# Window attention on one core: V leaves PSUM in one compact copy, and GpSimd copies its four quarters into the block-diagonal buffer

## The chip, the cores and the metric

The kernel runs on 1 core of one Trainium2 chip. The metric is the device time of one launch in microseconds. A core has TensorE (PE, with its weight loads as PEld), VectorE (DVE), ScalarE (ACT), GpSimd (POOL) and SyncE (SP), each with an instruction queue of its own that runs in order; they wait for each other by semaphores. Here SP issues all the transfers of the kernel.

## The reference

The input x holds 32 images of 16 x 16 positions with 96 channels, float32. Each image is normalised by groups of 3 channels; then its rows of 16 positions are windows in which attention with 3 heads of 32 channels runs, with a relative position bias, and x is added at the end.

```python
qkv = x @ Wqkv + bqkv                      # x is the normalised input, [32, 16, 16, 96]
q, k, v = jnp.split(qkv, 3, axis=-1)       # each to [B, G, P=16, H=3, DH=32]; q times DH ** -0.5
attn = jnp.einsum('bgihd,bgjhd->bghij', q, k)
attn = jax.nn.softmax(attn + bias[None, None], axis=-1)
out = jnp.einsum('bghij,bgjhd->bgihd', attn, v).reshape(B, G, P, D)
return out @ Wm + bm

x = x + _L0_conv_ref(_gn(x), ...)          # _gn: mean and variance over each image and group of 3 channels
```

## The kernel before

The input is cut into 16 chunks of 512 tokens (two images). A chunk goes through the engines in a software pipeline over five steps: in step s, chunk s is transposed and its statistics are taken, chunk s-1 is normalised and multiplied by Wqkv, chunk s-2 has its scores and softmax, chunk s-3 its product with V, and chunk s-4 its output product and residual. There are 20 steps: four written out, twelve in a hardware loop with four steps to a turn, four written out. Each engine has a function `step` that issues its work for one step in a fixed order, so the order of the code is the order in each engine's queue. `st.has(-2)` asks whether chunk s-2 exists, `st.n(-2)` is the count that a semaphore has when its work for chunk s-2 is done.

Windows are handled in pairs (32 tokens), four pairs to a block of 128 tokens, four blocks to a chunk. For the product with V each block has a block-diagonal matrix in SBUF, `v_bd`: in the rows of pair j only the columns of pair j are filled, the rest is zero, so that one matmul per block and head serves four pairs. Four more columns hold ones, one in the rows of each pair, and give the sums of the exponentials (PPB = 4 pairs, D = 32). The buffer has two slots, used in turn.

The lines that matter here:

- ACT's step (L374 to L424): two copies of k (L383); xn, the normalisation of chunk s-1 in two instructions (L394), which waits for `norm_ready` from POOL; four copies of V of chunk s-2 out of PSUM, one for each quarter of the partitions (L405); the exponential (L412); two copies of k (L421, L423) and the scaled q (L424).
- POOL's step (L324 to L355): five small operations that make `rstd` and `shift` of chunk s out of `group_stats` (mean_sq L332, var L334, var_eps L337, rstd L341, shift L343; shift increments `norm_ready`), then a copy of x of chunk s-2 into `y_out` (L355), which increments `x_kept` and lets SP load the next x into that slot.
- PE's step (L738 on): transposes of x (L638), output product (L652), scores (L672), the second head of k (L687, waits for xn), the product with V (L705), group statistics (L720), q and k (L731), V (L736).
- DVE's step (L575 on): transposes of k (L480, L482), channel statistics (L492 to L498), residual (L512), row maximum and its subtraction (L520, L527), reciprocal (L536), `group_stats` (L544), normalised output (L551) and two transposes (L563, L572). In steps 1 and 2 it also writes the bias tables (L466), and in step 1 the ones of `v_bd` (L454).

After a copy of V, `v_ready` releases the product with V one step later and lets PE write the next V into PSUM.

Of the kernel before, what the change touches and what calls it, by code (L numbers as in the profile page):

```python
# [34 lines left out]
P = 128  # L35
PAIR = 32
# [5 lines left out]
def build_preact_window_attention(nc, x, w_qkv, b_qkv, w_m, b_m, rel_table, out):  # L42
# [22 lines left out]
    with ExitStack() as ctx:  # L65
# [31 lines left out]
        k_bd = sb("k_bd", [P, 2, PAIRS, H, PAIR])  # L97
        k2_t = sb("k2_t", [P, NB, PAIR])

        v_bd = sb("v_bd", [P, 2, NB, H, PPB * D + PPB])  # L100
        row_max = sb("row_max", [P, NB * H])
        shifted = sb("shifted", [P, NB * H, PAIR])
        expd = sb("expd", [P, NB * H, PAIR])
# [13 lines left out]
        ps_o = ps_ok[0:C, :, 0:PPB * D + PPB]  # L117
# [39 lines left out]
        k2_t_ready = sem("k2_t_ready")  # L157
        k2_copied = sem("k2_copied")
        k2_ready = sem("k2_ready")
        v_ready = sem("v_ready")  # L160
        s_done = sem("s_done")
        max_ready = sem("max_ready")
        shifted_ready = sem("shifted_ready")
# [12 lines left out]
        class Step:  # L176
# [31 lines left out]
            def y_bank(self):  # L208

                return 1 if self.at(STEPS - 1) else 0  # L210

            def n_rstd(self, d, k):

                return self.value(X_SLOTS * RSTD_STEPS, (self.s + d) * RSTD_STEPS + k)

            def uses(self, d, slots):

                return self.value(16 * X_SLOTS // slots, 16 * ((self.s + d) // slots + 1))
# [29 lines left out]
        @block.sync  # L248
        def _(sp):
            def load(st, d):  # L250
                slot = (st.s + d) % X_SLOTS
                if st.after(d - X_SLOTS):
                    sp.wait_ge(x_kept, st.n(d - X_SLOTS))
                sp.dma_start(x_in[:, slot, :].rearrange("p (b c) -> p b c", b=NB), x_dram[st.chunk(d)]).then_inc(x_loaded[slot], 16)

            def store(st, d):
                par = (st.s + d) % 2
                sp.wait_ge(y_ready, st.n(d))
                sp.dma_start(out_dram[st.chunk(d)], y_out[:, par, :].rearrange("p (b c) -> p b c", b=NB)).then_inc(y_stored[par], 16)

            load(Step(0), 0)
            sp.dma_start(w_qkv_sb[0:C, :], w_qkv).then_inc(weights_loaded, 16)
            sp.dma_start(rel_sb[:, :], rel_table).then_inc(rel_loaded, 16)
            load(Step(1), 0)
            sp.wait_ge(dve_consts, 3)
            sp.dma_start(w_qkv_sb[C:C + 1, :], b_qkv.rearrange("(a n) -> a n", a=1)).then_inc(weights_loaded, 16)
            sp.dma_start(w_m_sb[0:C, :], w_m).then_inc(weights_loaded, 16)
            sp.dma_start(w_m_sb[C:C + 1, :], b_m.rearrange("(a n) -> a n", a=1)).then_inc(weights_loaded, 16)
            for c in range(2, X_SLOTS + 1):
                load(Step(c), 0)  # L270
            with sp.Fori(1, CHUNKS // X_SLOTS - 1) as it:
                cache = {}
                for u in range(X_SLOTS):
                    st = Step(u, sp, it, cache)
                    load(st, 1)
                    store(st, -X_SLOTS)
            for c in range(CHUNKS - X_SLOTS, CHUNKS):
                if c + 1 < CHUNKS:
                    load(Step(c), 1)
                store(Step(c), -X_SLOTS)  # L280
            for c in range(CHUNKS - X_SLOTS, CHUNKS):
                store(Step(c), 0)
            for par in range(2):
                sp.wait_ge(y_stored[par], 16 * (CHUNKS // 2))

        @block.gpsimd
        def _(pool):
# [24 lines left out]
            def mask_bias():  # L312
# [8 lines left out]
                                        pattern=[[0, H], [WIN, 2], [0, WIN]], channel_multiplier=-1).then_inc(bias_masked, 1)  # L321
                pool.wait_ge(bias_masked, 2)

            def step(st):  # L324
                if st.has(0):
                    par = st.s % 2
                    neg_mean = group_stats[:, 0, :]

                    if st.after(-3):
                        pool.wait_ge(x_kept, st.n(-3))  # L330
                    pool.wait_ge(group_copied, st.n(0))
                    nc.gpsimd.tensor_tensor(mean_sq[:, :], neg_mean, neg_mean, ALU.mult).then_inc(rstd_steps, 1)  # L332
                    pool.wait_ge(rstd_steps, st.n_rstd(0, 1))
                    nc.gpsimd.tensor_tensor(var[:, :], group_stats[:, 1, :], mean_sq[:, :], ALU.subtract).then_inc(rstd_steps, 1)  # L334
                    pool.wait_ge(rstd_steps, st.n_rstd(0, 2))
                    pool.sem_inc(pool_waited, 1)
                    nc.gpsimd.tensor_scalar(var_eps[:, :], var[:, :], 0.0, EPS, ALU.max, ALU.add).then_inc(rstd_steps, 1)  # L337
                    if st.after(-2):
                        pool.wait_ge(xn_ready, st.n(-2))
                    pool.wait_ge(rstd_steps, st.n_rstd(0, 3))  # L340
                    nc.gpsimd.tensor_tensor(rstd[:, par, :], var_eps[:, :], mhalf_t[:, :], ALU.pow).then_inc(rstd_steps, 1)  # L341
                    pool.wait_ge(rstd_steps, st.n_rstd(0, 4))
                    nc.gpsimd.tensor_tensor(shift[:, par, :], neg_mean, rstd[:, par, :], ALU.mult).then_inc(norm_ready, 1)  # L343
                if st.at(0):
# [15 lines left out]
        def _(act):  # L360
            def zero_slot(par):

                nc.scalar.copy(k_bd[0:C, par, :, :, :].rearrange("c n h k -> c (n h k)"),
                               zero_t[0:C, :].broadcast_to([C, PAIRS * H * PAIR])).then_inc(act_zeroed, 1)
                nc.scalar.copy(v_bd[:, par, :, :, :].rearrange("p b h n -> p (b h n)"),
                               zero_t[:, :].broadcast_to([P, NB * H * (PPB * D + PPB)])).then_inc(act_zeroed, 1)

            act.wait_ge(dve_consts, 1)
            zero_slot(0)
# [5 lines left out]
            def step(st):  # L375
# [21 lines left out]
                if st.has(-2):  # L397
# [1 line left out]

                    act.wait_ge(k2_ready, st.n(-2))  # L400
                    if st.after(-4):
                        act.wait_ge(pv_done, st.n(-4))
                    for j in range(PPB):
                        rows = slice(j * PAIR, (j + 1) * PAIR)
                        last = nc.scalar.copy(v_bd[rows, par, :, :, j * D:(j + 1) * D], v_ps[rows])  # L405
                    last.then_inc(v_ready, 1)

                    if st.after(-3):
                        act.wait_ge(exp_t_ready, st.n(-3))
# [19 lines left out]
        def _(dve):  # L429
# [8 lines left out]
            nc.vector.tensor_copy(q_t[C:P, :, :, :].rearrange("r s n q -> r (s n) q"),  # L438
                                  ident[C:P, C:P].unsqueeze(1).broadcast_to([PAIR, 2 * PAIRS, PAIR])).then_inc(eye_ready, 1)
            nc.vector.memset(o_t[C:P, :, :], 1.0).then_inc(dve_consts, 1)  # L440

            def copy_bias():

# [6 lines left out]
            def sum_columns():  # L450

                dve.wait_ge(act_zeroed, 4)
                for j in range(PPB):
                    last = nc.vector.memset(v_bd[j * PAIR:(j + 1) * PAIR, :, :, :, PPB * D + j:PPB * D + j + 1]  # L454
                                            .rearrange("p s b h n -> p (s b h) n"), 1.0)
                last.then_inc(dve_consts, 1)

            def spread_bias(par):

# [71 lines left out]
            def reciprocals(st):  # L531
                if st.has(-3):

                    for part, b0, b1 in st.parts(-3):
                        dve.wait_ge(pv_done, st.n(-3, part))
                        nc.vector.reciprocal(o_rcp[:, b0:b1, :], ps_o[:, b0:b1, PPB * D:]).then_inc(o_rcp_ready, 1)  # L536

            def group_means(st):
                if st.has(0):
# [6 lines left out]
            def normalise(st):  # L546
                if st.has(-3):

                    for part, b0, b1 in st.parts(-3):
                        dve.wait_ge(o_rcp_ready, st.n(-3, part))  # L550
                        nc.vector.tensor_tensor(o_n[:, b0:b1, :, :], ps_o[:, b0:b1, 0:PPB * D].rearrange("c b (j d) -> c b j d", j=PPB),  # L551
                                                o_rcp[:, b0:b1, :].unsqueeze(3).broadcast_to([C, b1 - b0, PPB, D]),
                                                ALU.mult).then_inc(o_normed, 1)

# [20 lines left out]
            def step(st):  # L575
# [4 lines left out]
                if not st.drains():  # L580
# [3 lines left out]
                    group_means(st)  # L584
                    if st.at(1):
                        spread_bias(0)
                        sum_columns()
                    if st.at(2):
                        spread_bias(1)
                    normalise(st)  # L590
# [20 lines left out]
        def _(pe):  # L611
# [78 lines left out]
            def exp_v(st):  # L690
                if st.has(-3):
                    par = (st.s - 3) % 2

                    if st.at(3):
                        pe.wait_ge(dve_consts, 6)
                    if st.at(STEPS - 2):
                        keep_warm(2)
                    pe.wait_ge(v_ready, st.n(-3))
                    if st.after(-4):
                        pe.wait_ge(o_normed, st.n(-4))  # L700
                    for part, b0, b1 in st.parts(-3):
                        pe.wait_ge(exp_t_ready, st.n(-3, part))
                        for b in range(b0, b1):
                            for h in range(H):
                                last = nc.tensor.matmul(ps_o[h * D:(h + 1) * D, b, :], exp_t[:, par, b, h, :], v_bd[:, par, b, h, :],  # L705
                                                        start=True, stop=True, tile_position=(0, h * D))
                        last.then_inc(pv_done, 1)

# [16 lines left out]
            def qkv(st):  # L725
                if st.has(-1):
# [4 lines left out]
                    nc.tensor.matmul(ps_q[:, :], w_qkv_sb[:, 0:C + D], xn_t[:, par, :], start=True, stop=True).then_inc(q_done, 1)  # L731

                    if st.after(-2):
                        pe.wait_ge(v_ready, st.n(-2))
                    for b in range(NB):
                        last = nc.tensor.matmul(ps_v[:, b, :], xn_t[:, par, b * P:(b + 1) * P], w_qkv_sb[:, 2 * C - D:3 * C],  # L736
                                                start=True, stop=True)
# [46 lines left out]
```

## Time and profile before

| | |
|---|---|
| median of 3 runs | 113.14 us (113.03 to 114.87) |
| profiled execution | 113.2 us, of which its span 111.5 us |
| granted TensorE clock | 1.00 of full speed |

The span is the time from the first to the last instruction that the trace shows; what the whole execution takes beyond it lies around it. All starts below are in us from the span's start. A busy share says how long an engine worked, not whether anything waited for it: that is read from the chain of waits, which goes back from the last instruction to what released it, and from the timeline of one step.

### The profile page before, as it was taken

The page shows a single profiled execution, that of the slowest core. Times are in us where ns is not written, and L with a number is a line of the kernel's source. Part 1 is how long each engine was busy: PE and PEld are TensorE (multiplying, and loading weights), DVE is VectorE, ACT ScalarE, POOL GpSimd, SP SyncE. Part 2 cuts the span into 40 slices and gives each one's busy share as a digit, 9 for nine tenths or more (in the row PEclk, how much of TensorE's full clock was granted, in tenths as well). Part 3 has the DMA queues.
Part 4 walks back from the last instruction along what each step waited for, and adds up shares of the span by engine and source line. Part 5 has one row for each costly group of instructions (what it writes and reads, how often), then busy time and mean ns, then how long its engine had stood idle before and what let it go on. Part 6 is the DMA issues. An engine that isn't in the chain of part 4 may idle for free.

```text
span 111.5 us, 4023 instructions
## 1 busy us (share of the span) xinstructions
PE 98.2 (88%) x1434; PEld 78.1 (70%) x1434; DVE 96.1 (86%) x276; ACT 97.9 (88%) x199; POOL 37.5 (34%) x111
## 2 busy tenths in 40 slices
PE   2998795898999999999999999999999998997880
PEld 2875544777777877878787777777787776775670
DVE  5852899699999999999999999999999999688960
ACT  7994799999999999999999999999999999999200
POOL 6742717060515142433324151506070705100000
PEclk9999999999999999999999999999999999999999
DMA  2630000203222132314050505050413102200034
GB/s 75 165 96 0 0 6 0 71 3 79 74 71 76 47 100 58 83 22 119 5 137 0 141 0 141 0 136 5 112 29 90 51 0 71 53 23 0 18 88 115
DMA packets 17191, 6.57 MB, mean 59 GB/s; under 512 B 17084, under 2 KB 17181, under 8 KB 17181
## 3 DMA queue, kind: packets, MB, share of 16 engines
q1 hardware_dynamic: 17180, 6.44, 21.9%
q8 instruction: 6, 0.10, 0.3%
q14 instruction: 5, 0.03, 0.1%
HBM read 3.30 MB, written 3.15 MB: 58 GB/s over the span
## 4 chain that ended last, share of the span: by engine, by line
ACT 65%; issue 17%; PE 6%; POOL 3%; DMA 2%; DVE 2%; ACTq 1%; POOLq 0%; DVEq 0%
ACT v_bd L405 23%; ACT xn_t L394 15%; ACT k_bd L423 8%; ACT expd L412 7%; ACT q_t L424 6%; ACT k_bd L383 5%; DMA x_in<-in_x_dram 2%; ACT k_bd L421 2%; PE ps_q L616 2%; POOL rstd L341 1%; PE ps_y L652 1%; PE ps_y L720 1%; POOL mean_sq L332 1%; PE ps_x L652 1%; PE ps_x L638 1%
## 5 line engine op out<-in xcount | busy, mean ns | idle before, releaser
L405 ACT COPY v_bd<-ps_v 32x384 f32<-32x384 f32 x64 | 29.9, 466 | 0.6
L736 PEld LDWEIGHTS ps_v<-w_qkv_sb,xn_t 128*128 128x128 f32 x128 | 16.7, 191 | 7.8 <-ACT v_bd L405 5.1
L332 POOL TENSOR_TENSOR mean_sq<-group_stats 96x2 f32<-96x2 f32 x16 | 4.5, 284 | 45.6 <-DVE group_stats L544 45.6
L672 PE MATMUL ps_s<-k_bd,q_t 128*32 128x96 f32 x496 | 13.6, 248 | 6.2 <-ACT k_bd L383 5.4
L731 PE MATMUL ps_q<-xn_t,w_qkv_sb 128*128 128x512 f32 x32 | 18.0, 644 | 0.0
L705 PE MATMUL ps_ok<-v_bd,exp_t 128*32 128x132 f32 x384 | 17.6, 278 | 0.4 <-DVE exp_t L563 0.4
L652 PE MATMUL ps_y<-w_m_sb,o_t 128*128 128x96 f32 x120 | 17.0, 284 | 0.5 <-DVE o_t L572 0.4
L652 PEld LDWEIGHTS ps_y<-w_m_sb,o_t 128*128 128x128 f32 x120 | 14.5, 191 | 4.0 <-DVE o_t L572 3.8
L687 PE MATMUL ps_ok<-xn_t,w_qkv_sb 128*32 128x512 f32 x32 | 16.7, 604 | 0.5 <-ACT xn_t L394 0.4
L394 ACT ACTIVATE xn_t<-ps_x,shift,rstd 96x256 f32<-96x256 f32 x32 | 16.2, 556 | 0.9 <-POOL shift L343 0.5
L736 PE MATMUL ps_v<-w_qkv_sb,xn_t 128*128 128x128 f32 x128 | 16.9, 275 | 0.0
L672 PEld LDWEIGHTS ps_s<-k_bd,q_t 128*32 128x32 f32 x496 | 10.5, 109 | 8.7 <-issue 7.7
L705 PEld LDWEIGHTS ps_ok<-v_bd,exp_t 128*32 128x32 f32 x384 | 13.7, 109 | 0.7 <-issue 0.6
L492 DVE BATCH_NORM_STATS2 chan_parts<-ps_x 96x6 f32<-96x256 f32 x32 | 12.1, 419 | 1.5 <-PE ps_x L638 1.1
L341 POOL TENSOR_TENSOR rstd<-var_eps,mhalf_t 96x2 f32<-96x2 f32 x16 | 11.5, 717 | 1.5 <-POOL var_eps L337 0.3
L551 DVE TENSOR_TENSOR o_n<-ps_ok,o_rcp 96x512 f32<-96x512 f32 (+1 forms) x17 | 11.0, 654 | 0.2
L572 DVE STREAM_TRANSPOSE o_t<-o_n 96x512 f32<-96x512 f32 (+1 forms) x17 | 10.8, 640 | 0.0
L421 ACT COPY k_bd<-ps_ok 32x512 f32<-32x512 f32 x16 | 9.3, 580 | 1.6 <-PE ps_ok L687 1.3
L638 PE MATMUL ps_x<-ident,x_in 128*96 128x128 f32 x64 | 10.5, 290 | 0.1
L482 DVE STREAM_TRANSPOSE k_bd<-ps_v 32x128 f32<-32x128 f32 x32 | 9.9, 309 | 0.7
L527 DVE TENSOR_TENSOR shifted<-ps_s,row_max 128x384 f32<-128x384 f32 (+1 forms) x16 | 8.7, 545 | 1.5
L520 DVE TENSOR_REDUCE row_max<-ps_s 128x12 f32<-128x384 f32 (+1 forms) x16 | 8.6, 538 | 1.6 <-PE ps_s L672 1.6
(60 smaller groups left out, 146.6 us busy)
## 6 DMA issues: line engine op xcount, KB each, us to landing
x_in<-in_x_dram SPq DMA_DIRECT2D x16, 192.0 KB, 2.6
out_dram<-y_out SPq DMA_DIRECT2D x16, 192.0 KB, 2.2
w_qkv_sb<-in_L_conv_Wqkv_dram SPq DMA_DIRECT2D x1, 108.0 KB
w_m_sb<-in_L_conv_Wm_dram SPq DMA_DIRECT2D x1, 36.0 KB
rel_sb<-in_L_conv_rel_table_dram SPq DMA_DIRECT2D x1, 0.6 KB
w_qkv_sb<-in_L_conv_bqkv_dram SPq DMA_DIRECT2D x1, 1.1 KB
w_m_sb<-in_L_conv_bm_dram SPq DMA_DIRECT2D x1, 0.4 KB
```

The lines of the kernel that those rows point to most:

```text
L341: nc.gpsimd.tensor_tensor(rstd[:, par, :], var_eps[:, :], mhalf_t[:, :], ALU.pow).then_inc(rstd_steps, 1)
L394: last = nc.scalar.activation(dst, src, ACT.Identity, bias=shift[:, par, i:i + 1], scale=rstd[:, par, i:i + 1])
L405: last = nc.scalar.copy(v_bd[rows, par, :, :, j * D:(j + 1) * D], v_ps[rows])
L421: nc.scalar.copy(k_bd[D:2 * D, par, :, 1, :], ps_k1.rearrange("d (n k) -> d n k", k=PAIR)).then_inc(k1_ready, 1)
L492: last = nc.vector.bn_stats(chan_parts[:, i, :], x_banks[st.s % 2][0:C, i * IMG:(i + 1) * IMG])
L638: last = nc.tensor.transpose(ps_x[st.s % 2][0:C, b, :], x_in[:, slot, b * C:(b + 1) * C], ident[:, :])
L652: last = nc.tensor.matmul(y_ps[st.y_bank()][:, b * C:(b + 1) * C], o[:, b, :], w_m_sb[:, :], start=True, stop=True)
L672: last = nc.tensor.matmul(pair_s.rearrange("q h k -> q (h k)"), q_t[:, par, n, :], k_bd[:, par, n, :, :].rearrange("r h k -> r (h k)"), st ...
L687: nc.tensor.matmul(ps_k1, w_qkv_sb[:, C + D:C + 2 * D], xn_t[:, par, :], start=True, stop=True, tile_position=(0, C)).then_inc(k1_done, 1)
L705: last = nc.tensor.matmul(ps_o[h * D:(h + 1) * D, b, :], exp_t[:, par, b, h, :], v_bd[:, par, b, h, :], start=True, stop=True, tile_positi ...
L731: nc.tensor.matmul(ps_q[:, :], w_qkv_sb[:, 0:C + D], xn_t[:, par, :], start=True, stop=True).then_inc(q_done, 1)
L736: last = nc.tensor.matmul(ps_v[:, b, :], xn_t[:, par, b * P:(b + 1) * P], w_qkv_sb[:, 2 * C - D:3 * C], start=True, stop=True)
```

## The change

V of chunk s-2 leaves PSUM in one ACT copy of all 128 partitions into a compact buffer `v_sb`, which has 33 columns for each block and head: 32 of V and one that holds 1.0 and is written once by DVE. POOL then copies the four quarters of the partitions of `v_sb` into `v_bd`, one after the other, each with a wait for the one before. `v_bd` now holds pair j's columns and its column of ones together, with j outermost. The semaphore `v_ready` is replaced by `v_copied` (from ACT) and `v_spread` (from POOL, four counts to a chunk). The product with V waits for `v_spread`, the V matmuls for `v_copied`. SP's loop of loads and stores is written out.

```diff
-        v_bd = sb("v_bd", [P, 2, NB, H, PPB * D + PPB])
+        v_sb = sb("v_sb", [P, 2, NB, H, D + 1])
+        v_bd = sb("v_bd", [P, 2, PPB, NB, H, D + 1])
...
-            for c in range(2, X_SLOTS + 1):
+            for c in range(2, X_SLOTS):
                 load(Step(c), 0)
-            with sp.Fori(1, CHUNKS // X_SLOTS - 1) as it:
-                cache = {}
-                for u in range(X_SLOTS):
-                    st = Step(u, sp, it, cache)
+            for s in range(3, STEPS):
+                st = Step(s)
+                if X_SLOTS <= s + 1 < CHUNKS:
                     load(st, 1)
+                if st.has(-X_SLOTS):
                     store(st, -X_SLOTS)
...
+            def spread_v(st):
+                if st.has(-2):
+                    par = st.s % 2
+
+                    if st.at(2):
+                        pool.wait_ge(act_zeroed, 4)
+                        pool.wait_ge(dve_consts, 6)
+                    if st.after(-4):
+                        pool.wait_ge(pv_done, st.n(-4))
+                    if st.after(-3) and not st.x_stays(-3):
+                        pool.wait_ge(x_kept, st.n(-3))
+                    pool.wait_ge(v_copied, st.n(-2))
+                    pool.sem_inc(pool_waited, 1)
+                    for j in range(PPB):
+                        rows = slice(j * PAIR, (j + 1) * PAIR)
+                        nc.gpsimd.tensor_copy(v_bd[rows, par, j, :, :, :].rearrange("k b h e -> k (b h e)"),
+                                              v_sb[rows, par, :, :, :].rearrange("k b h e -> k (b h e)")).then_inc(v_spread, 1)
+                        pool.wait_ge(v_spread, st.n_spread(-2, j + 1))
+                        pool.sem_inc(pool_waited, 1)
+
             def step(st):
+                spread_v(st)
                 if st.has(0):
...
                     if st.after(-4):
-                        act.wait_ge(pv_done, st.n(-4))
-                    for j in range(PPB):
-                        rows = slice(j * PAIR, (j + 1) * PAIR)
-                        last = nc.scalar.copy(v_bd[rows, par, :, :, j * D:(j + 1) * D], v_ps[rows])
-                    last.then_inc(v_ready, 1)
+                        act.wait_ge(v_spread, st.n_spread(-4, PPB))
+                    nc.scalar.copy(v_sb[:, par, :, :, 0:D], v_ps).then_inc(v_copied, 1)
...
+            nc.vector.memset(v_sb[:, :, :, :, D:D + 1].rearrange("p s b h e -> p (s b h) e"), 1.0).then_inc(dve_consts, 1)
...
-                        nc.vector.reciprocal(o_rcp[:, b0:b1, :], ps_o[:, b0:b1, PPB * D:]).then_inc(o_rcp_ready, 1)
+                        nc.vector.reciprocal(o_rcp[:, b0:b1, :], ps_o[:, b0:b1, :, D]).then_inc(o_rcp_ready, 1)
...
-                    pe.wait_ge(v_ready, st.n(-3))
+                    pe.wait_ge(v_spread, st.n_spread(-3, PPB))
...
-                                last = nc.tensor.matmul(ps_o[h * D:(h + 1) * D, b, :], exp_t[:, par, b, h, :], v_bd[:, par, b, h, :],
+                                last = nc.tensor.matmul(ps_o[h * D:(h + 1) * D, b, :, :], exp_t[:, par, b, h, :], v_bd[:, par, :, b, h, :],
...
-                        pe.wait_ge(v_ready, st.n(-2))
+                        pe.wait_ge(v_copied, st.n(-2))
```

What stands in GpSimd's queue for one step of the hardware loop before, from one y_out copy to the next (the names in brackets are the semaphores that a row waits for):

```order
L355 COPY y_out<-x_in 128x384 [waits norm_ready,y_stored1,x_loaded3]
L331 REGISTER_ALU [waits x_kept]
L332 TENSOR_TENSOR mean_sq<-group_stats 96x2 [waits group_copied]
L333 REGISTER_ALU
L334 TENSOR_TENSOR var<-group_stats,mean_sq 96x2 [waits rstd_steps]
L335 REGISTER_ALU
L337 TENSOR_SCALAR var_eps<-var 96x2 [waits rstd_steps]
```

And after the change, in the same step of the loop:

```order
L376 COPY y_out<-x_in 128x384 [waits norm_ready,y_stored1,x_loaded3]
L339 COPY v_bd<-v_sb 32x396 [waits v_copied,pv_done,x_kept]
L339 COPY v_bd<-v_sb 32x396 [waits v_spread] x3
L352 REGISTER_ALU [waits v_spread,x_kept]
L353 TENSOR_TENSOR mean_sq<-group_stats 96x2 [waits group_copied]
L354 REGISTER_ALU
L355 TENSOR_TENSOR var<-group_stats,mean_sq 96x2 [waits rstd_steps]
```

The four copies stand between the y_out copy and mean_sq; the statistics of chunk s come behind the spread of chunk s-2.

ACT's queue in one step of the loop before, from xn to the exponential and on:

```order
L394 ACTIVATE xn_t<-ps_x,shift,rstd 96x256 [waits v_done,norm_ready]
L394 ACTIVATE xn_t<-ps_x,shift,rstd 96x256
L405 COPY v_bd<-ps_v 32x12x32 [waits pv_done,k2_ready]
L405 COPY v_bd<-ps_v 32x12x32 x3
L412 ACTIVATE expd<-shifted 128x384 [waits shifted_ready,exp_t_ready]
```

And after:

```order
L415 ACTIVATE xn_t<-ps_x,shift,rstd 96x256 [waits v_done,norm_ready]
L415 ACTIVATE xn_t<-ps_x,shift,rstd 96x256
L423 REGISTER_ALU [waits k2_ready]
L424 COPY v_sb<-ps_v 128x12x32 [waits v_spread]
L430 ACTIVATE expd<-shifted 128x384 [waits shifted_ready,exp_t_ready]
```

One copy of 128 partitions stands where four copies of 32 stood, still behind xn.

## Rows read from the trace of the kernel before

**Rows 1.** The page, part 1: busy us (share of the span) xinstructions of each engine.
```profile
PE 98.2 (88%) x1434; PEld 78.1 (70%) x1434; DVE 96.1 (86%) x276; ACT 97.9 (88%) x199; POOL 37.5 (34%) x111
```

**Rows 2.** The page, part 4: the chain that ended last, by engine and by line.
```profile
ACT 65%; issue 17%; PE 6%; POOL 3%; DMA 2%; DVE 2%; ACTq 1%; POOLq 0%; DVEq 0%
ACT v_bd L405 23%; ACT xn_t L394 15%; ACT k_bd L423 8%; ACT expd L412 7%; ACT q_t L424 6%; ACT k_bd L383 5%; DMA x_in<-in_x_dram 2%; ACT k_bd L421 2%; PE ps_q L616 2%; POOL rstd L341 1%; PE ps_y L652 1%; PE ps_y L720 1%; POOL mean_sq L332 1%; PE ps_x L652 1%; PE ps_x L638 1%
```

**Rows 3.** Windows of one period: us; busy us (xinstructions) by engine; clock; DMA share; GB/s.
```profile
55.63:61.45 5.82, 5.59 (x91) 4.53 (x86) 5.56 (x17) 5.64 (x14) 2.02 (x6) 1.00 0.25 68
```

**Rows 4.** Timeline, ACT in one step: start us, us, engine line op out<-in xcount.
```profile
60.44 1.01 ACT L394 ACTIVATE xn_t<-ps_x,shift,rstd 96x256 f32<-96x256 f32 x2
61.35 1.90 ACT L405 COPY v_bd<-ps_v 32x384 f32<-32x384 f32 x4
63.28 0.52 ACT L412 ACTIVATE expd<-shifted 128x384 f32<-128x384 f32 x1
...
65.64 0.60 ACT L383 COPY k_bd<-k_t 32x128 f32<-32x128 f32 x2
66.26 1.01 ACT L394 ACTIVATE xn_t<-ps_x,shift,rstd 96x256 f32<-96x256 f32 x2
```

**Rows 5.** Timeline, the statistics chain on POOL (in brackets: idle before, releaser).
```profile
57.30 0.10 DVE L544 TENSOR_REDUCE group_stats<-ps_y 96x4 f32<-96x8 f32 x1
...
57.49 0.19 POOL L332 TENSOR_TENSOR mean_sq<-group_stats 96x2 f32<-96x2 f32 x1 [3.10 <-DVE group_stats L544]
57.76 0.19 POOL L334 TENSOR_TENSOR var<-group_stats,mean_sq 96x2 f32<-96x2 f32 x1
...
58.14 0.22 POOL L337 TENSOR_SCALAR var_eps<-var 96x2 f32<-96x2 f32 x1 [0.19 <-POOL var L334]
58.45 0.72 POOL L341 TENSOR_TENSOR rstd<-var_eps,mhalf_t 96x2 f32<-96x2 f32 x1
...
59.24 0.19 POOL L343 TENSOR_TENSOR shift<-group_stats,rstd 96x2 f32<-96x2 f32 x1
...
59.70 0.51 POOL L355 COPY y_out<-x_in 128x384 f32<-128x384 f32 x1 [0.26 <-POOL shift L343]
```

**Rows 6.** By line: duration ns min/median/max, first and last start us, forms.
```profile
L355 POOL COPY y_out<-x_in x14: 502/507/508, 19.3 to 94.6; 128x384 f32<-128x384 f32 x14
...
L332 POOL TENSOR_TENSOR mean_sq<-group_stats x16: 192/192/959, 6.5 to 92.4; 96x2 f32<-96x2 f32 x16
```

**Rows 7.** Groups by line, two memsets of POOL: busy us, mean ns, idle before.
```profile
L291 POOL MEMSET rel_hot<- 49x512 f32 x1 | 0.5, 523 | 0.0
...
L289 POOL MEMSET ident<- 128x128 f32 x1 | 0.2, 205 | 0.3 <-POOLq L773 0.3
```

**Rows 8.** Timeline, steps 1 and 2: shift, xn, and DVE's bias table.
```profile
13.62 0.19 POOL L343 TENSOR_TENSOR shift<-group_stats,rstd 96x2 f32<-96x2 f32 x1
...
13.85 1.01 ACT L394 ACTIVATE xn_t<-ps_x,shift,rstd 96x256 f32<-96x256 f32 x2 [0.17 <-POOL shift L343]
...
16.27 0.96 DVE L466 COPY k_bd<-k_bd 32x1536 f32<-32x1536 f32 x1
16.31 0.96 POOL L332 TENSOR_TENSOR mean_sq<-group_stats 96x2 f32<-96x2 f32 x1 [2.50 <-DVE group_stats L544]
```

**Rows 9.** Timeline, the last xn and the drain.
```profile
95.39 1.01 ACT L394 ACTIVATE xn_t<-ps_x,shift,rstd 96x256 f32<-96x256 f32 x2
...
101.21 1.92 ACT L405 COPY v_bd<-ps_v 32x384 f32<-32x384 f32 x4
...
104.27 1.10 PE L705 MATMUL ps_ok<-v_bd,exp_t 128*32 128x132 f32 x24 [0.43 <-DVE exp_t L563]
```

**Rows 10.** Timeline, DVE's channel statistics in the steady loop.
```profile
61.09 0.16 DVE L495 TENSOR_TENSOR chan_sq<-chan_parts 96x4 f32<-96x4 f32 x1
```

**Rows 11.** The page, part 6 (KB each, us to landing), and PE's transposes of x.
```profile
x_in<-in_x_dram SPq DMA_DIRECT2D x16, 192.0 KB, 2.6
...
58.72 0.60 PE L638 MATMUL ps_x<-ident,x_in 128*96 128x128 f32 x4
```

More of the change, by code:

```diff
@@ L116, in build_preact_window_attention @@
         ps_y = ps("ps_y", [P, 512])
-        ps_o = ps_ok[0:C, :, 0:PPB * D + PPB]
+        ps_o = ps_ok[0:C, :, 0:PPB * (D + 1)].rearrange("c b (j e) -> c b j e", e=D + 1)
         ps_k1 = ps_ok[C:P, NB // 2:NB, :].rearrange("d b t -> d (b t)")
@@ L159, in build_preact_window_attention @@
         k2_ready = sem("k2_ready")
-        v_ready = sem("v_ready")
+        v_copied = sem("v_copied")
+        v_spread = sem("v_spread")
         s_done = sem("s_done")
@@ L210, in y_bank, with n_spread, uses @@
                 return 1 if self.at(STEPS - 1) else 0
+            def n_spread(self, d, k):
+                return self.value(X_SLOTS * PPB, (self.s + d) * PPB + k)
             def n_rstd(self, d, k):
                 return self.value(X_SLOTS * RSTD_STEPS, (self.s + d) * RSTD_STEPS + k)
-            def uses(self, d, slots):
-                return self.value(16 * X_SLOTS // slots, 16 * ((self.s + d) // slots + 1))
+            def uses(self, d, slots, parts=1):
+                return self.value(16 * parts * X_SLOTS // slots, 16 * parts * ((self.s + d) // slots + 1))
             def chunk(self, d):
@@ L268, in _ @@
             sp.dma_start(w_m_sb[C:C + 1, :], b_m.rearrange("(a n) -> a n", a=1)).then_inc(weights_loaded, 16)
-            for c in range(2, X_SLOTS + 1):
+            for c in range(2, X_SLOTS):
                 load(Step(c), 0)
-            with sp.Fori(1, CHUNKS // X_SLOTS - 1) as it:
-                cache = {}
-                for u in range(X_SLOTS):
-                    st = Step(u, sp, it, cache)
+            for s in range(3, STEPS):
+                st = Step(s)
+                if X_SLOTS <= s + 1 < CHUNKS:
                     load(st, 1)
+                if st.has(-X_SLOTS):
                     store(st, -X_SLOTS)
[L277 to L282, printed above, removed]
             for par in range(2):
@@ L364, in zero_slot @@
                                zero_t[0:C, :].broadcast_to([C, PAIRS * H * PAIR])).then_inc(act_zeroed, 1)
-                nc.scalar.copy(v_bd[:, par, :, :, :].rearrange("p b h n -> p (b h n)"),
-                               zero_t[:, :].broadcast_to([P, NB * H * (PPB * D + PPB)])).then_inc(act_zeroed, 1)
+                nc.scalar.copy(v_bd[:, par, :, :, :, :].rearrange("p j b h e -> p (j b h e)"),
+                               zero_t[:, :].broadcast_to([P, PPB * NB * H * (D + 1)])).then_inc(act_zeroed, 1)
             act.wait_ge(dve_consts, 1)
@@ L448, in copy_bias @@
                 last.then_inc(bias_copied, 1)
[L450 to L456, printed above, removed]
             def spread_bias(par):
@@ L550, in normalise @@
                         dve.wait_ge(o_rcp_ready, st.n(-3, part))
-                        nc.vector.tensor_tensor(o_n[:, b0:b1, :, :], ps_o[:, b0:b1, 0:PPB * D].rearrange("c b (j d) -> c b j d", j=PPB),
+                        nc.vector.tensor_tensor(o_n[:, b0:b1, :, :], ps_o[:, b0:b1, :, 0:D],
                                                 o_rcp[:, b0:b1, :].unsqueeze(3).broadcast_to([C, b1 - b0, PPB, D]),
@@ L586, in step @@
                         spread_bias(0)
-                        sum_columns()
                     if st.at(2):
@@ L692, in exp_v @@
                     par = (st.s - 3) % 2
-                    if st.at(3):
-                        pe.wait_ge(dve_consts, 6)
                     if st.at(STEPS - 2):
                         keep_warm(2)
-                    pe.wait_ge(v_ready, st.n(-3))
+                    pe.wait_ge(v_spread, st.n_spread(-3, PPB))
                     if st.after(-4):
```

## The prediction

> **What bounds the kernel now.** I read the shares first. Three engines are busy for 86 to 88% of the span and GpSimd (POOL) for 34% [rows 1], so the shares alone do not say which one sets the pace. The chain of waits does: 65% of it is ScalarE (ACT), and its largest single line, with 23%, is L405, the four copies of V out of PSUM [rows 2]. The timeline of one step shows how. xn (L394) starts at 60.44 and again at 66.26, and ACT goes from one piece to the next in between: xn, four V copies in 1.90, the exponential, three more copies, two small ones, xn again [rows 4]. The loop's period is 5.82 us and is ACT's own length. The same holds from the second xn at 13.85 [rows 8] to the last at 95.39 [rows 9]: 81.54 us, which is 14 periods of 5.82.
>
> The two other things to read there are room and order. VectorE (DVE) is busy for 5.56 of the 5.82 [rows 3], so a faster ACT would soon meet DVE: at the very most 0.26 us a period can be won. POOL is busy for 2.02 of 5.82 [rows 3]. Its work is the statistics chain, five small operations from mean_sq at 57.49 to the end of shift at 59.43, which starts 0.09 after DVE has written group_stats [rows 5]. shift releases the next xn: in rows 8 it ends at 13.81 and xn starts at 13.85. In the steady loop shift ends at 59.43 and xn starts at 60.44 [rows 4, 5], so the chain has 1.01 us to spare.
>
> **What the change removes.** ACT loses three of four copies. The four take 1.90, one 0.47 [rows 4]; the new one has four times the partitions and the same 384 elements in each. The exponential on 128x384 takes 0.52 [rows 4], so I bound the copy by 0.47 and 0.52 and take 0.47, the copy's own row. ACT's length falls by 1.43 to 4.39. That is worth nothing by itself beyond the 0.26 that DVE leaves.
>
> **What it adds.** POOL gets four copies of 32x396 in each step, ahead of the statistics chain, each of the last three waiting for the one before. Nothing about them is in the trace of before, so I price them by neighbours.
> - *The copy.* POOL's copy of 128x384 takes 507 ns, 502 to 508 in all 14 [rows 6]. With 12 more elements at about 1 ns, 0.52. From below, two memsets give (523-205)/(512-128) = 0.83 ns an element [rows 7], so 205 + 268 x 0.83 = 0.43. I take 0.52, as it is the same operation between the same memories.
> - *The hand-off between two copies.* The code waits for the copy's own semaphore and then increments pool_waited. The same pair stands between var and var_eps: 0.19. A wait alone, between mean_sq and var, costs 0.08; several waits and the increment, between shift and the y_out copy, 0.26 [rows 5]. I take 0.19, and 0.08 to 0.26 for the range.
> - *Into the first copy.* 0.09 from another engine [rows 5] and 0.11 for the increment (0.19 - 0.08): 0.20. *Out of the last:* wait, increment and one more wait: 0.20.
>
> **What that does to the path.** The edit closes a ring that was not there. ACT copies V after xn; POOL spreads that V before it computes the statistics; the statistics release the next xn; and the next V copy stands behind it on ACT. What is queued behind POOL's wait for V is therefore the chain, and what waits for the chain is xn. One turn of the ring:
>
> - xn start to V copy start: 61.35 - 60.44 = 0.91 [rows 4]
> - V copy: 0.47
> - hand-off to POOL: 0.20
> - four copies: 4 x 0.52 = 2.08
> - three hand-offs between: 3 x 0.19 = 0.57
> - hand-off to mean_sq: 0.20
> - chain: 59.43 - 57.49 = 1.94 [rows 5]
> - shift to xn: 0.04 [rows 8]
>
> Sum 6.41, against 5.82. The ring is longer than ACT's 4.39 and DVE's 5.56, so it sets the period: +0.59.
>
> Period by period: 13 of the 14 cost 0.59, together 7.67. The other is step 2, the first one with a spread, where DVE writes the second bias table. There rows 8 show a price that the steady loop has not: mean_sq, 0.192 in the median [rows 6], took 0.96 from 16.31 and ended at 17.27, as DVE's copy L466 (16.27 to 17.23) ended. After the change POOL's copies run there: V is copied by 13.85 + 0.91 + 0.47 = 15.23, the POOL copies start at 15.43 and 16.14, and the second lasts until 16.66. If DVE waits for it, DVE's copy runs 16.66 to 17.62 and the third POOL copy starts at 17.62 in place of 16.85: +0.77. If DVE doesn't wait, the third starts at 17.23: +0.38; without any contention 0. I take 0.77, because in rows 8 the one that came second waited for the one under way. Step 2 costs 0.59 + 0.77 = 1.36. The ring adds 7.67 + 1.36 = 9.03.
>
> The Trainium skill has a rule on this ("SBUF — State Buffer", section "Who interferes with whom"): DVE and GpSimd share a port pair, a DVE copy in a two-port mode holds it, and whoever issues first has it for the whole instruction. The trace agrees in the one direction it shows, 0.96 for 0.192. By the rule the term is the 0.77; without it, 0.
>
> **What is hidden.** P times V (L705) waits for the spread now, but on TensorE it stands behind a product that waits for the next xn, and the spread ends 0.91 + 0.47 + 0.20 + 2.08 + 0.57 = 4.23 after xn, when the next is 6.41 away: 2.2 us of cover. The y_out copy ends about 6.37 + 0.26 + 0.51 - 6.41 = 0.73 after the next xn, and the x load that waits for it lands 2.6 later [rows 11], at 3.3 and some tenths for its issue; the transposes that need it stood at 58.72 [rows 11], 4.1 after the xn of 5.82 before 60.44. About half a us of cover is left; gone, it would cost what it overruns. SP's loop is unrolled with the same loads and stores in the same order: 0. DVE's column of ones is 24 elements per row once in place of four such memsets: 0. In the drain no chain follows the spread, so no ring turns. The last V copy starts at 101.21 and L705 at 104.27 [rows 9]; after the change 101.21 + 0.47 + 0.20 + 2.65 = 104.53, 0.26 late at most, and V's release of ACT can bring the steps before it forward by some tenths. I count 0, between -0.4 and +0.3.
>
> **Sum.** The profiled execution took 113.2 us with a span of 111.5, so 1.7 lie around it; the median of the runs is 113.14, the same within 0.1. 111.5 + 9.0 + 1.7 = 122.2 us.
>
> **Rivals.**
> 1. *The hand-offs are cheap, and it is not slower.* The place is the ring, the price a copy with its hand-off. At 0.52 + 0.19 each the ring is 6.41; it falls to 5.82 if each of the four costs 0.15 less, 0.56. With a hand-off of 0.08 throughout (five times 0.11 less) it is 5.86; with copies of 0.43 as well, 5.50, under DVE's 5.56. Then the period is between 5.56 and 5.86, and the time 113.2 - 14 x 0.26 = 109.6 to 113.2 + 14 x 0.04 + 0.8 = 114.6, about 113. For it speaks the row of 0.08; against it that the spread has the increment behind every wait, and the row with both has 0.19 each time.
> 2. *The ring is only a little too long*, 5.98 to 6.2: 115.5 to 119.5. One of the two cheap ends would do it.
> 3. *POOL and DVE meet in every step.* At a period of 6.41 DVE's small operations on the channel statistics (0.16 for chan_sq [rows 10], two more like it) come to lie beside shift, with which they did not coincide before (shift ends 59.43 [rows 5], chan_sq came over 1 us later). If shift waits for one, the ring grows by up to 0.16: 14 x 0.16 = 2.2, 124.4 us. With hand-offs of 0.26 (five times 0.07) and a V copy of 0.52 the ring is 6.81: 122.2 + 14 x 0.40 = 127.8. By the rule of the Trainium skill named above, two inputs from SBUF are enough for such a meeting; no row of before shows it in the steady loop.
> 4. *ACT's relief reaches the end*: the ring is short and DVE is all that is left, under 110.9. It needs a period of 5.66 or less.
>
> **How the numbers follow.** The forecast, 119.5 to 125.5 around 122.2, gets 0.62. Rival 1 gets 0.13, rival 2 0.12, rival 3 beyond 125.5 0.11, rival 4 0.02. Within 2% (about what a measurement of this kernel tells from no change) means 110.9 to 115.4, so same 0.13, faster 0.02, slower 0.62 + 0.12 + 0.11 = 0.85. Rivals 1 and 4 lie below 115.5 and some 0.05 above 127.5, which leaves out 0.20.
>
> **What would show it.** In the profile after: a chain of waits in which POOL's L339 holds about a third; xn starts 6.4 apart; four POOL copies near 0.52 with 0.19 between; mean_sq waiting for the spread and no longer for DVE's group_stats; ACT's xn idle before it, waiting for shift; ACT's busy time down by about 16 x 1.43 = 23 us. The prediction is wrong if xn starts stay 5.8 apart, if copies on 32 partitions take far from 0.52, or if the gaps between them are near 0.08.

## The result, and the profile after

The change makes the kernel slower by 7 to 8%: 1.084 times the time of before in the first comparison (95% interval 1.071 to 1.097), and 1.074 (1.072 to 1.076) in a second one with more executions, whose median is 121.66 us against 113.2 for the kernel before. The forecast was 122.2, with 0.85 on slower. Some executions of either kernel take 1.5 to 4.5 us longer than its shortest (three of the four behind the first median, 124.52); the ratios here and below leave out those more than 1.5% above the shortest, and what lengthens them was not settled, as their mean granted clock is below 0.99 in some and 1.00 in others. The profiled execution took 121.75 us with a span of 119.9, where before has 113.2 and 111.5.

The page of the changed kernel, part 1 (busy us, share of the span, instructions) and part 4 (the chain of waits by engine and by line):

```profile
PE 96.4 (80%) x1434; PEld 78.3 (65%) x1434; DVE 96.7 (81%) x273; ACT 75.3 (63%) x151; POOL 69.7 (58%) x175
...
POOL 36%; issue 16%; ACT 10%; DVE 5%; PE 5%; POOLq 4%; ACTq 0%; DVEq 0%
POOL v_bd L339 20%; POOL rstd L362 7%; ACT xn_t L415 6%; ACT v_sb L424 4%; POOL var_eps L358 2%; POOL shift L364 2%; POOL var L355 2%; POOL mean_sq L353 2%; PE ps_ok L713 2%; DVE o_t L583 1%; PE ps_x L662 1%; PE ps_q L739 1%; PE ps_v L744 1%; DVE o_n L562 1%; POOLq L342 1%
```

ACT gave up 22.6 us of work and POOL took on 32.2 [rows 1]. No engine is busier than 81%, and still the kernel is slower: the chain has moved from ACT with 65% [rows 2] to POOL with 36%. In the loop it runs from L339 through the statistics chain to xn and V's copy, the four members of the ring.

ACT in one step of the changed kernel, from the timeline (it answers to rows 4):

```profile
39.97 1.01 ACT L415 ACTIVATE xn_t<-ps_x,shift,rstd 96x256 f32<-96x256 f32 x2 [0.94 <-POOL shift L364]
40.88 0.46 ACT L424 COPY v_sb<-ps_v 128x384 f32<-128x384 f32 x1
41.94 0.52 ACT L430 ACTIVATE expd<-shifted 128x384 f32<-128x384 f32 x1 [0.59 <-DVE shifted L538]
...
46.37 1.01 ACT L415 ACTIVATE xn_t<-ps_x,shift,rstd 96x256 f32<-96x256 f32 x2 [0.99 <-POOL shift L364]
```

xn starts 6.40 apart where it was 5.82, and ACT now stands idle for 0.94 and 0.99 ahead of it, with POOL's shift named as what ended the wait. One V copy takes 0.46.

POOL in the same step (it answers to rows 5):

```profile
41.60 0.51 POOL L339 COPY v_bd<-v_sb 32x396 f32<-32x396 f32 x1 [0.91 <-ACT v_sb L424]
42.27 0.51 POOL L339 COPY v_bd<-v_sb 32x396 f32<-32x396 f32 x1 [0.17 <-POOL v_bd L339]
42.94 0.51 POOL L339 COPY v_bd<-v_sb 32x396 f32<-32x396 f32 x1 [0.17 <-POOL v_bd L339]
43.62 0.52 POOL L339 COPY v_bd<-v_sb 32x396 f32<-32x396 f32 x1 [0.17 <-POOL v_bd L339]
44.40 0.19 POOL L353 TENSOR_TENSOR mean_sq<-group_stats 96x2 f32<-96x2 f32 x1 [0.26 <-POOL v_bd L339]
...
46.14 0.19 POOL L364 TENSOR_TENSOR shift<-group_stats,rstd 96x2 f32<-96x2 f32 x1
```

The ring can be read off these two fences: xn at 39.97, V copied at 41.34, the first POOL copy at 41.60, the last ends at 44.14, mean_sq at 44.40, shift ends at 46.33, xn at 46.37. mean_sq waits for the fourth copy and no longer for DVE's group_stats.

The groups by wait (us in total, times, longest) show the turn of the ring as the longest waits:

```profile
POOL v_bd L339 <- ACT v_sb L424: 16.5, 16, 1.7
PEld ps_ok L697 <- ACT xn_t L415: 15.6, 15, 1.7
ACT xn_t L415 <- POOL shift L364: 14.1, 16, 1.7
```

POOL waits for V, ACT for shift, and TensorE for xn, each in nearly every step.

Step 2, where DVE's copy of the second bias table meets the spread (answers to rows 8):

```profile
16.23 0.50 POOL L339 COPY v_bd<-v_sb 32x396 f32<-32x396 f32 x1 [0.16 <-POOL v_bd L339]
16.89 1.03 POOL L339 COPY v_bd<-v_sb 32x396 f32<-32x396 f32 x1 [0.17 <-POOL v_bd L339]
...
16.34 1.21 DVE L477 COPY k_bd<-k_bd 32x1536 f32<-32x1536 f32 x1
```

Both are longer than alone: DVE's copy 1.21 for 0.96, POOL's third copy 1.03 for 0.50. POOL's third copy begins while DVE's copy runs and ends 0.37 after it, at 17.92 against 17.55.

### The profile page after: what moved, and what is told of

The parts are those of the page before. It is cut to its first block, busy times and chain, and to the rows that moved or that the text cites. A ratio compares the mean times of both kernels' runs of the same rounds, so it can differ in the third digit from the quotient of the medians.

```text
span 119.9 us, 4113 instructions
## 1 busy us (share of the span) xinstructions
PE 96.4 (80%) x1434; PEld 78.3 (65%) x1434; DVE 96.7 (81%) x273; ACT 75.3 (63%) x151; POOL 69.7 (58%) x175
## 4 chain that ended last, share of the span: by engine, by line
POOL 36%; issue 16%; ACT 10%; DVE 5%; PE 5%; POOLq 4%; ACTq 0%; DVEq 0%
POOL v_bd L339 20%; POOL rstd L362 7%; ACT xn_t L415 6%; ACT v_sb L424 4%; POOL var_eps L358 2%; POOL shift L364 2%; POOL var L355 2%; POOL mean_sq L353 2%; PE ps_ok L713 2%; DVE o_t L583 1%; PE ps_x L662 1%; PE ps_q L739 1%; PE ps_v L744 1%; DVE o_n L562 1%; POOLq L342 1%
## 5 line engine op out<-in xcount | busy, mean ns | idle before, releaser
L339 POOL COPY v_bd<-v_sb 32x396 f32<-32x396 f32 x64 | 33.2, 518 | 24.4 <-ACT v_sb L424 16.5
L662 PE MATMUL ps_y<-w_m_sb,o_t 128*128 128x96 f32 x120 | 15.9, 276 | 0.2 <-DVE o_t L583 0.2
L430 ACT ACTIVATE expd<-shifted 128x384 f32<-128x384 f32 (+1 forms) x17 | 8.5, 504 | 10.4 <-DVE shifted L538 10.4
L697 PEld LDWEIGHTS ps_ok<-xn_t,w_qkv_sb 128*32 128x32 f32 x32 | 2.2, 107 | 16.4 <-ACT xn_t L415 15.6
L441 ACT COPY k_bd<-ps_q 32x512 f32<-32x512 f32 x16 | 9.3, 580 | 5.7 <-PE ps_q L739 5.6
L404 ACT COPY k_bd<-k_t 32x128 f32<-32x128 f32 x32 | 9.4, 294 | 3.1 <-DVE k_t L491 2.8
L547 DVE RECIPROCAL o_rcp<-ps_ok 96x16 f32<-96x16 f32 (+1 forms) x17 | 4.2, 246 | 8.2 <-PE ps_ok L713 8.1
```

The costliest lines, as they stand in the source:

```text
L339: nc.gpsimd.tensor_copy(v_bd[rows, par, j, :, :, :].rearrange("k b h e -> k (b h e)"), v_sb[rows, par, :, :, :].rearrange("k b h e -> k (b ...
L662: last = nc.tensor.matmul(y_ps[st.y_bank()][:, b * C:(b + 1) * C], o[:, b, :], w_m_sb[:, :], start=True, stop=True)
L697: nc.tensor.matmul(ps_k1, w_qkv_sb[:, C + D:C + 2 * D], xn_t[:, par, :], start=True, stop=True, tile_position=(0, C)).then_inc(k1_done, 1)
```

## Experiments

All start from the changed kernel; the diffs show the lines that matter, against the changed kernel. A period is the distance of two starts of xn in the steady loop; "xn to xn" is from the second to the last, 14 periods: 81.54 in the kernel before [rows 8, 9] and 90.03 in the changed one (13.92 to 103.95).

**e8, five copies: the suspected cost, a quarter more of it.** SPREAD is 5, and the last quarter is copied twice.

```diff
-                    for j in range(PPB):
+                    for i in range(SPREAD):
+                        j = min(i, PPB - 1)
```

> The changed kernel with a fifth POOL copy in each step (the last quarter is copied twice). Ring theory: one copy and one hand-off more, 0.51 + 0.17 = 0.68 in each of 14 periods: the period 6.40 becomes 7.08, and the time 121.75 becomes 131.3. Rival: something else is as long as the ring (DVE, 5.7 busy of 6.4), and part of the copy hides: 124 to 129.

Median 133.28 (ratio 1.178, 1.175 to 1.181). The first and the last xn of the 14 periods, on ACT's timeline:

```profile
14.04 1.01 ACT L417 ACTIVATE xn_t<-ps_x,shift,rstd 96x256 f32<-96x256 f32 x2 [0.16 <-POOL shift L366]
...
113.63 1.01 ACT L417 ACTIVATE xn_t<-ps_x,shift,rstd 96x256 f32<-96x256 f32 x2 [1.62 <-POOL shift L366]
```

xn to xn is 99.59, which is 9.56 over the changed kernel; 14 x 0.68 = 9.52 was due. The whole added copy with its hand-off lands on the time, nothing of it hides. The profiled execution took 132.02, which is 0.7 above the expected 131.3, and that 0.7 lies behind the last xn: from there to the end it is 16.67 where the changed kernel has 15.95. The median is another 1.3 higher, which was not followed up.

**e2, one wait behind all four copies: the hand-offs taken out.**

```diff
                                               v_sb[rows, par, :, :, :].rearrange("k b h e -> k (b h e)")).then_inc(v_spread, 1)
-                        pool.wait_ge(v_spread, st.n_spread(-2, j + 1))
-                        pool.sem_inc(pool_waited, 1)
+                    pool.wait_ge(v_spread, st.n_spread(-2, PPB))
+                    pool.sem_inc(pool_waited, 1)
```

> The changed kernel without the three waits and increments between the four copies; one wait behind the last is left. Ring theory: each of the three gaps of 0.17 shrinks to 0.1 or less, so the period falls from 6.40 by 0.2 to 0.5, and by more if the fixed parts of copies overlap; 14 times that is 3 to 7 us, so 115 to 119 us by the profiled execution's 121.75. Rival, that POOL's copies delay DVE or ACT in another way and the ring is not what counts: the period stays at 6.4.

117.59 (1.039, 1.037 to 1.042). POOL in one step, the four copies in one row, and the next turn:

```profile
46.76 2.22 POOL L339 COPY v_bd<-v_sb 32x396 f32<-32x396 f32 x4 [1.01 <-ACT v_sb L424]
49.23 0.19 POOL L353 TENSOR_TENSOR mean_sq<-group_stats 96x2 f32<-96x2 f32 x1 [0.26 <-POOL v_bd L339]
...
52.82 2.22 POOL L339 COPY v_bd<-v_sb 32x396 f32<-32x396 f32 x4 [0.89 <-ACT v_sb L424]
```

The four take 2.22 in place of 2.54, and the copies start 6.06 apart: 0.32 off the spread takes 0.34 off this turn and 0.32 off the mean of the last twelve (26.98 to 99.82, 6.07 each). xn to xn is 86.03, 4.00 less than in the changed kernel, and the median is 4.1 under its 121.66. The ring answers in both directions, one to one.

**e6, two quarters by POOL and two by ACT: half of the change.** SPREAD is 2; the waits and the column of ones that go with it are left out here.

```diff
...
-                    nc.scalar.copy(v_sb[:, par, :, :, 0:D], v_ps).then_inc(v_copied, 1)
+                    nc.scalar.copy(v_sb[0:SPREAD * PAIR, par, :, :, 0:D], v_ps[0:SPREAD * PAIR]).then_inc(v_copied, 1)
+                    for j in range(SPREAD, PPB):
+                        rows = slice(j * PAIR, (j + 1) * PAIR)
+                        last = nc.scalar.copy(v_bd[rows, par, j, :, :, 0:D], v_ps[rows])
+                    last.then_inc(v_direct, 1)
...
```

> Half of the change: ACT copies quarters 0 and 1 in one compact copy, which POOL spreads in two copies, and then quarters 2 and 3 straight into the block-diagonal buffer as before. Ring theory: two copies and two hand-offs less, 2 x (0.51 + 0.17), take the ring from 6.40 to 5.05; ACT needs 1.90 - 1.42 = 0.48 less than before, 5.3; so DVE sets the pace with the 5.76 that e3 has. Time 113.2 - 14 x 0.06 = 112.3, 112 to 113, a little under before. Rival: any spread on POOL costs, ring or not (DVE and POOL in each other's way): half the loss stays, 116 to 118.

111.66 (0.986, 0.985 to 0.988), a little under the 112 to 113 expected. It is 8% under the changed kernel and 1.4% under the kernel before: the interval leaves out 1, but 1.4% is less than the 2% that the prediction takes for a clear change. Part 4 of its page, and POOL and DVE at the statistics in one step:

```profile
DVE 57%; PE 10%; issue 10%; ACT 1%; DVEq 1%
```

```profile
56.26 0.51 POOL L341 COPY v_bd<-v_sb 32x396 f32<-32x396 f32 x1 [0.17 <-POOL v_bd L341]
...
57.02 0.19 POOL L355 TENSOR_TENSOR mean_sq<-group_stats 96x2 f32<-96x2 f32 x1 [0.26 <-DVE group_stats L571]
...
58.77 0.19 POOL L366 TENSOR_TENSOR shift<-group_stats,rstd 96x2 f32<-96x2 f32 x1
...
59.71 1.01 ACT L417 ACTIVATE xn_t<-ps_x,shift,rstd 96x256 f32<-96x256 f32 x2
```

mean_sq waits for DVE's group_stats again, shift ends 0.75 before xn, and the ring is open. DVE has the chain, with a mean period of 5.74 (xn at 13.84 and 94.26, 14 periods). So a spread on POOL as such costs nothing here; the third and the fourth copy do. e6 also keeps what else came with the change (SP's loop written out, the new order of v_bd's columns, the compact buffer), so none of that carries the loss.

**e3, the compact copy alone, without the price.** POOL spreads in steps 2 and 3 only; the spread of 14 chunks is left out.

```diff
-                spread_v(st)
+                if st.at(2, 3):
+                    spread_v(st)
...
-                    pe.wait_ge(v_spread, st.n_spread(-3, PPB))
+                    pe.wait_ge(v_spread, PPB if st.at(3) else 2 * PPB)
+                    pe.wait_ge(v_copied, st.n(-3))
```

> ACT's part alone: V leaves PSUM in one compact copy, but POOL spreads it in steps 2 and 3 only, to fill both slots once; later chunks use the stale V, so the spread of 14 of 16 chunks is left out. It shows what the relief of ACT is worth if nothing is paid for it. Theory: DVE sets the pace with 5.56 busy of a period, so the period is 5.6 to 5.8 and the time 110 to 113 us, under before by 3% at most, though ACT has 1.4 us less in each step. Rival: ACT was the only bound, the period falls towards ACT's 4.4 to 5.0, 100 us or less.

114.0 (1.007, 1.005 to 1.009), above the range that I gave. The two steps that keep the spread still pay for it: with their 6.91 and 6.43 from the changed kernel, twelve periods of 5.76, and its 13.9 and 16.0 for start and drain, an estimate of the span is 112.3, which the executions near 114.0 have. The profiled execution took 118.49: its second xn stands at 16.26 in place of 13.92, and TensorE's granted clock is 0.50, half of full speed, between 24 and 28 us, behind a stretch of 4 us in which TensorE was busy for 1.62. From 40 to 100 us the granted clock is 1.00, and only this part is read. ACT late in it:

```profile
94.90 1.01 ACT L416 ACTIVATE xn_t<-ps_x,shift,rstd 96x256 f32<-96x256 f32 x2
95.82 0.47 ACT L425 COPY v_sb<-ps_v 128x384 f32<-128x384 f32 x1
97.67 0.52 ACT L431 ACTIVATE expd<-shifted 128x384 f32<-128x384 f32 x1 [1.38 <-DVE shifted L539]
...
100.66 1.02 ACT L416 ACTIVATE xn_t<-ps_x,shift,rstd 96x256 f32<-96x256 f32 x2
```

The period is 5.76, as in most turns of e6. ACT's 1.43 of relief reappears almost whole as 1.38 of waiting for DVE's shifted. The relief is worth 5.82 - 5.76 = 0.06 a period, not the 0.26 that DVE's busy time allowed at most. TensorE is as full as DVE in this loop (58.02 and 57.31 us busy of the 60 from 40 to 100); that DVE sets the pace is read from the chain of e6, and from e7, where the period falls once work is taken from DVE.

**e1, the chain ahead of the spread: the order turned round.**

```diff
             def step(st):
-                spread_v(st)
                 if st.has(0):
...
                 if st.at(0):
                     mask_bias()
+                spread_v(st)
```

> The changed kernel with one change: on POOL the statistics chain of a step stands ahead of the four copies of V, which then come between shift and the y_out copy. If the forecast ring alone set the pace (xn, V copy, four copies, chain, xn: 6.40 in the trace), it is gone, and the period falls to what DVE needs, 5.6 to 5.8, 111 to 113 us. My own working says that another ring closes: on TensorE the group statistics product stands behind P times V, which now waits for copies that stand behind the chain. From the trace of the changed kernel: start of P times V to the end of group_stats 1.6, 0.1 to mean_sq, chain 1.94, hand-off 0.2, copies 2.54, 0.05 to TensorE: 6.4. Then the period stays at 6.4 and the time at 120 to 123 us, with PE waiting for the copies in place of ACT for shift.

Median 119.35, the shortest execution 118.14, between the two expected ranges, so the trace has to say why. Periods are 5.9 to 6.2 in the steady loop, 6.08 in the mean of the last ten (38.56 to 99.33): shorter than the ring of the change, longer than DVE's 5.76. One turn, from POOL to TensorE and back:

```profile
47.98 0.19 POOL L352 TENSOR_TENSOR mean_sq<-group_stats 96x2 f32<-96x2 f32 x1 [0.71 <-DVE group_stats L555]
...
49.73 0.19 POOL L363 TENSOR_TENSOR shift<-group_stats,rstd 96x2 f32<-96x2 f32 x1
49.92 0.51 POOL L339 COPY v_bd<-v_sb 32x396 f32<-32x396 f32 x1
...
51.95 0.52 POOL L339 COPY v_bd<-v_sb 32x396 f32<-32x396 f32 x1 [0.17 <-POOL v_bd L339]
52.52 0.83 PEld L713 LDWEIGHTS ps_ok<-v_bd,exp_t 128*32 128x32 f32 x24 [0.25 <-POOL v_bd L339]
...
53.86 0.10 DVE L555 TENSOR_REDUCE group_stats<-ps_y 96x4 f32<-96x8 f32 x1
...
54.04 0.19 POOL L352 TENSOR_TENSOR mean_sq<-group_stats 96x2 f32<-96x2 f32 x1 [0.72 <-DVE group_stats L555]
```

The second ring is there, with the members worked out ahead: chain, copies, P times V waiting for the last copy, group statistics behind it on TensorE, group_stats, chain. It is 6.06 long and not 6.4: the hand-off into the copies is nothing here (V was copied long before), and from P times V to group_stats it is 1.44, not 1.6. A second wait came that I had not named: the y_out copy stands 2.7 later behind shift, so x is loaded later, and TensorE waited 5.5 us in 12 steps for the x transfer, against 0.2 once in the changed kernel. Turning the order round moves the loss, it does not remove it.

**e7, POOL takes work from DVE.** e6, with e2's single wait behind its two copies, and the three DVE operations on the channel statistics as four POOL operations ahead of the spread.

```diff
             def step(st):
+                channel_sums(st)
                 spread_v(st)
```

> e6, with the one wait of e2 behind the two copies, and with the three small DVE operations on the channel statistics moved to POOL as four (ahead of the spread). If DVE sets the pace in e3 and e6, taking about 0.4 of its work away lets the period fall to 5.4 to 5.5, where ACT (5.3) and POOL's own sum (four operations 1.1, two copies 1.3, chain 1.94, y_out copy 0.5, hand-offs 0.6: 5.4) stand: 113.2 - 14 x 0.35 = 108, 107 to 111 us. Rival: POOL's queue in its order becomes the next ring, as it did in the change; the period stays at 5.8 or rises, 113 us or more.

114.74 (1.006, 1.004 to 1.008), above the expected 107 to 111. The steady period did fall, to 5.62 (23.07 to 96.18 on ACT's timeline in 13 periods), but the loop starts later:

```profile
16.74 1.01 ACT L436 ACTIVATE xn_t<-ps_x,shift,rstd 96x256 f32<-96x256 f32 x2
```

The second xn is at 16.74 in place of 13.84 in e6, 2.90 later, and the 14 periods behind it bring back 0.98 (79.44 in place of 80.42). Of the 2.90, 0.69 stand at the first xn already (9.26 in place of 8.57): the four POOL operations take 0.91 there, the three of DVE 0.36. The other 2.21 come between the first and the second xn, where TensorE's matmuls take nearly twice as long as in e6. Eight of them here, and the same eight in e6:

```profile
9.71 2.08 PE L656 MATMUL ps_q<-ident 128*128 128x128 f32 x8
```

```profile
8.05 1.16 PE L643 MATMUL ps_q<-ident 128*128 128x128 f32 x8
```

The granted clock reads 1.00 there in both. Ahead of this stretch TensorE had waited 0.66 for POOL's chan_stats; whether that wait brings it on is not shown, as e3's profiled execution, without e7's edit, has such matmuls in the same place (eight in 2.07 from 9.23). Neither theory had the start in it, nor what sets the pace of the loop, by part 4 of the page:

```profile
PE 54%; DVE 9%; issue 6%; DMA 4%; POOL 3%; ACT 1%; POOLq 0%; DVEq 0%; ACTq 0%
```

It is TensorE, busy for 21.73 of 22.27 us in four periods (73.91 to 96.18). Its 5.59 of 5.82 stood in rows 3 (the first entry), above DVE's 5.56, and the prediction and my expectation passed it over.

**e4, dummies in TensorE's pause.** Two matmuls of 128x128 where TensorE waits for xn.

```diff
+                    if not st.at(1, 2):
+                        keep_warm(2)
                     pe.wait_ge(xn_ready, st.n(-1))
```

> The changed kernel with two more dummy matmuls of 128x128 in each step on TensorE, where it waits some 0.9 us for xn. The profiled execution of the changed kernel took 121.75 us with a mean granted clock of 0.995, others 123.45 to 125.86 with 0.965 to 0.986. Theory: the pause that the ring puts into TensorE in every step lets the granted clock fall for a stretch, and that costs the 2 to 4 us; with the pause filled the clock stays at 1.00 and the times close up at 121 to 122.5. Rival: the spread of the times has another cause, and the clock is only a witness; then the times stay between 121.7 and 126. Should the dummies be in the way, every execution is over 122.

Median 121.66 (1.075, 1.073 to 1.077), the six executions 121.53 to 124.78. TensorE's waiting for xn fell from 13.0 to 3.5 us, the period stayed at 6.39, and the times did not close up to the 121 to 122.5 of the theory. The pause is not what the change costs.

**e5, the changed kernel again.**

> The changed kernel once more, unaltered, beside runs of the kernel before on the same chip. Four executions of it took 121.75 to 125.86, and e4 with TensorE's pauses filled took 121.5 to 124.8, so the pauses in the steady loop are not what spreads the times. If a fall of the granted clock is something that happens to any of these kernels in some executions (the kernel before has 113.0 to 116.3 in e1's runs), most executions now take 121.5 to 122 and a minority 123 to 126. If the change itself brings it on, most are above 123 again.

Median 121.66, the six executions 121.41 to 125.65, four of them below 121.8. Median and spread are those of e4 without its dummies, so the theory behind e4, that the pause in each step spreads the times, is not borne out. What does was not settled: five of the ten executions of the changed kernel in both comparisons took over 123.

## Why the prediction was right, and where it missed

**The mechanism.** The ring was forecast at 6.41 and is 6.40 (6.39 over the last 13 periods). e8 and e2 show that the time follows it one to one in both directions, e6 that it is harmless once it is shorter than DVE's part. Rival 1 needed each copy with its hand-off at 0.56; it is 0.68. Rival 2 needed a ring of 6.2 at most. Rival 4 is out too: with no spread to pay for, the loop stays at 5.76 (e3). The cover that was worked out for x held: TensorE waited for its transfer only once, 0.2 us.

**Its terms.** V copy to first POOL copy 0.26 (forecast 0.20), copies 0.51 (0.52), hand-offs between them 0.17 (0.19), last copy to mean_sq 0.26 (0.20), chain 1.93 (1.94), shift to xn 0.04, as forecast. Two are too small by 0.06 each; the copies with the gaps between them, 2.54 where 2.65 was forecast, make up for 0.11 of it. That the sum comes within 0.01 is luck: it is closer than its parts.

**Step 2, mis-sized.** I added 0.77 for the meeting with DVE's bias table; it cost about 0.5. The period from the second to the third xn is 6.91 (13.92 to 20.83), 0.51 over the ring. The direction was right: DVE's copy, begun while POOL's second copy ran, took 1.21 for 0.96, but it lost 0.25 and not the 0.39 that POOL's second copy still had to run; and POOL's third copy lost 0.53 of the 0.66 that DVE's copy still had to run. So the one that came second lost time in both, though less than the full wait that the working counted; why less is not shown. The rule of the Trainium skill ("SBUF — State Buffer", "Who interferes with whom"), that whoever issues first has the shared pair for the whole instruction and the other is blocked, agrees with both rows in who loses, and is above them in how much.

**The drain, mis-sized by little.** Counted as 0, between -0.4 and +0.3; from the last xn to the end it is 15.95 where it was 16.11.

**The sum.** 13 x 0.57 + 1.09 - 0.16 + 0.07 (the first xn) = 8.4, which is 119.9 - 111.5. Forecast was 9.03: the 0.6 too much is step 2 (0.27), the drain (0.16) and 0.02 a period (0.26), less the 0.07 of the first xn.

**The room, taken too wide.** The prediction let 0.26 us a period be won at the very most, from DVE's 5.56 alone. It did not look at TensorE's 5.59 in rows 3, which leaves 0.23. With nothing to pay for, e3 won 0.06 a period, and e7, with work taken from DVE as well, 0.20. The forecast did not rest on this bound, as the ring is longer.

**Rival 3.** The meeting that it feared did not come: shift takes 191 to 193 ns in all 16 steps. DVE and POOL meet twice in the loop, at 27.34 and 53.04, both times beside the y_out copy, and it is DVE that loses. Its last operation on the channel statistics, by line (duration ns min/median/max):

```profile
L509 DVE SCALAR_TENSOR_TENSOR chan_stats<-chan_parts,chan_sq x16: 150/159/472, 5.8 to 97.6; 96x4 f32<-96x4 f32 x16
```

It took 0.47 at 53.04, beside POOL's y_out copy that had begun at 53.00. That is DVE's time and not the ring's, and the period from 52.85 to 59.16 is no longer than the others, 6.31.

**What I expected in the profile.** L339 was to hold about a third of the chain; the page gives it 20% of the span. In the loop alone it is the third: from 40 to 59 us the chain gives L339 32.3%. The page's share is one of the whole span, of which its chain covers 76%: it reaches back to 27.35 us only, and ends with the drain.

## What to carry to other kernels

In a pipeline like this one, work moved to an idle engine is priced by the ring that it closes, not by the busy shares: follow the moved work to what stands behind it in that engine's queue, and that to whoever feeds the moved work again. Where such a ring is longer than the slowest engine, the time follows it one to one; where it is shorter, the move was free here, so half of the change can win a little where the whole loses. And before relieving the engine on the chain, look at the next one: here DVE stood 0.06 us a period behind ACT, and TensorE 0.14 behind DVE.

## What the runs showed that was not expected

POOL copies of 32x396 with no wait between them take 2.22 for four, 0.56 each, and 2.54 with the waits: a hand-off that shows as a gap of 0.17 is worth only 0.11. And ACT's copy out of PSUM takes 0.46 to 0.47 on 128 partitions, as it did on 32, so the compact copy does cost a quarter of the four.
